# Score units of an attention layer merged, and a list order that counts changes of TensorE's tiling

**Trace summary.** How to read it: one execution, slowest core, us unless ns; L and a number is a source line. 1 busy time by engine, 2 the same in 40 slices (tenths; PEclk the granted TensorE clock), 3 DMA queues, 4 the chain that set the end, 5 groups by cost and what they waited for, 6 DMA issues and landing times.

```text
span 4018.3 us, 61587 instructions
## 1 busy us (share of the span) xinstructions
PE 3760.5 (94%) x19488; PEld 2328.4 (58%) x19488; DVE 3169.5 (79%) x6074; ACT 2658.1 (66%) x4142; POOL 2253.1 (56%) x1756
## 2 busy tenths in 40 slices
PE   7999998999999999998889999999999999999997
PEld 3656655656555565665555555565555656556564
DVE  3788999989999999999676775867758677695863
ACT  6778778777887878786345565565555655556555
POOL 4787998988999989998541321413214132141411
PEclk9999999999999999999799999999999999999999
DMA  4445554444555545555321222212222122131111
GB/s 154 125 149 168 157 164 150 156 159 154 169 159 169 157 150 162 167 167 170 124 88 36 73 73 65 75 47 72 65 65 78 52 73 65 57 96 58 57 46 28
DMA packets 251029, 442.07 MB, mean 110 GB/s; under 512 B 25860, under 2 KB 80596, under 8 KB 249812
## 3 DMA queue, kind: packets, MB, share of 16 engines
q1 hardware_dynamic: 250708, 438.14, 35.4%
HBM read 366.39 MB, written 69.21 MB: 108 GB/s over the span
## 4 chain that ended last, share of the span: by engine, by line
PE 52%; DVE 11%; ACT 7%; issue 6%; POOL 1%; DMA 1%; SPq 0%; DVEq 0%; ACTq 0%; POOLq 0%
PE ps L1521 6%; PE ps L1420 6%; PE ps L1529 6%; PE ps L1382 4%; PE ps L1401 4%; PE ps L1451 3%; PE ps L1457 3%; PE ps L1283 3%; PE ps L1333 2%; DVE ps L1921 2%; PE ps L1293 2%; DVE ps L1943 2%; PE ps L1462 1%; PE ps L1428 1%; PE ps L1277 1%
## 5 line engine op out<-in xcount | busy, mean ns | idle before, releaser
L2167 POOL TENSOR_TENSOR drive<-du,b_wide 128x1024 f32<-128x1024 f32 x512 | 1202.1, 2363 | 202.0 <-DVE held L1921 119.5
L2202 POOL TENSOR_SCALAR_AFFINE_SELECT exps<-exps 128x256 f32<-128x256 f32 x512 | 223.2, 439 | 1132.7 <-ACT exps L1546 1129.0
L1546 ACT ACTIVATE exps<-ps 128x1024 f32<-128x1024 f32 (+3 forms) x768 | 619.2, 810 | 341.8 <-PE ps L1401 318.9
L1546 ACT ACTIVATE ps<-delta,neg_a 128x512 f32<-128x512 f32 x1024 | 681.8, 685 | 151.1 <-DVE heavy L1899 137.0
L1943 DVE CUSTOM_DVE_ANT_0 ps<-ps,later 128x128 f32<-128x128 f32 (+3 forms) x1024 | 484.5, 512 | 219.5 <-PE ps L1382 209.8
L1333 PE MATMUL ps<-p_all,heavy 128*128 128x128 f32 x3072 | 443.0, 281 | 71.6 <-DVE heavy L1899 64.6
L1333 PEld LDWEIGHTS ps<-p_all,heavy 128*128 128x128 f32 x3072 | 364.4, 144 | 242.8 <-DVE heavy L1899 119.9
L1899 DVE TENSOR_TENSOR heavy<-c_wide,ps 128x512 f32<-128x512 f32 x704 | 468.1, 671 | 8.2 <-issue 4.1
L1921 DVE TENSOR_TENSOR_SCAN ps<-ps,carry,drive 128x512 f32<-128x512 f32 x352 | 441.6, 1273 | 32.5 <-ACT ps L1546 32.3
L1921 DVE TENSOR_TENSOR_SCAN ps<-ps,drive 128x512 f32<-128x512 f32 x352 | 420.3, 1214 | 49.9 <-ACT ps L1546 47.7
L1946 DVE TENSOR_REDUCE smax<-ps 128x2 f32<-128x1024 f32 x256 | 311.9, 1218 | 107.3 <-PE ps L1382 95.3
(11 more groups left out here) (197 smaller groups left out, 6568.7 us busy)
## 6 DMA issues: line engine op xcount, KB each, us to landing
b_wide<-bc_dram SPq DMA_DIRECT2D x512, 256.0 KB, 3.4
c_wide<-bc_dram SPq DMA_DIRECT2D x512, 256.0 KB, 3.5
stacks<-parts SPq DMA_DIRECT2D x192, 256.0 KB, 2.4
qs<-stacks SPq DMA_DIRECT2D x128, 192.0 KB
ks<-stacks SPq DMA_DIRECT2D x128, 192.0 KB, 4.3
x_row<-in_x SPq DMA_DIRECT2D x14, 1024.0 KB, 7.6
resid<-mix SPq DMA_DIRECT2D x9, 1024.0 KB, 5.4
x_row<-resid SPq DMA_DIRECT2D x9, 1024.0 KB, 5.4
```

The costliest lines, as they stand in the source:

```text
L1546: return nc.scalar.activation(out_, in_, func, **kw)
L2167: G.tensor_tensor(drive[:, g % DRIVE_SLOTS, :, :], du[:, e, :, :], wide(b_wide[:, g % B_SLOTS, :], MD), ALU.mult).then_inc(driven, 1)
```

**Starting point.**

| what | value |
|---|---|
| time, median of 3 runs | 4015.3 us (4014.3 to 4017.3) |
| span of the profiled execution | 4018.3 us |
| TensorE busy | 3760.5 us, 94% |
| VectorE busy | 3169.5 us, 79% |
| ScalarE busy | 2658.1 us, 66% |
| GpSimd busy | 2253.1 us, 56% |
| chain that ended last, by engine | TensorE 52%, VectorE 11%, ScalarE 7%, issue 6% |
| score matmuls, queries on partitions (L1382) | 322.0 us in 1536 |
| score matmuls, keys on partitions (L1401) | 312.0 us in 1536 |
| attention times values (L1420) | 313.0 us in 3072 |

**Reference program.**

```python
q, k, v = (qkv[:, :, 0], qkv[:, :, 1], qkv[:, :, 2])
scores = jnp.einsum('bihd,bjhd->bhij', q, k) * scale
causal = i[:, None] >= i[None, :]
scores = jnp.where(causal[None, None], scores, -jnp.inf)
attn = jax.nn.softmax(scores, axis=-1)
seq_out = jnp.einsum('bhij,bjhd->bihd', attn, v).reshape(Bx, Tx, Dx)
...
h = jnp.einsum('bsd,hd->bsh', x, W1) + scale * jnp.einsum('bsd,bhd->bsh', x, m1) + b1
h = jax.nn.gelu(h, approximate=False)
out = jnp.einsum('bsh,oh->bso', h, W2) + scale * jnp.einsum('bsh,boh->bso', h, m2) + b2
```

**Patch.** Per pair of heads the 12 "sm" units become 9 and the 12 "st" units become 10: narrow neighbours on the diagonal share one unit and one pair of banks. The matmuls, their columns and weights, the exponentials' columns and the columns that VectorE reads stay the same; ScalarE takes a merged unit in one instruction, VectorE reads it in the same pieces as before and gives the banks back after the last. The list scheduler gets new lengths for the units, a mode for each unit on TensorE, 0.1 us for each change of mode (TURN), a time for the first matmul after one or after idle time (FIRST), a priority that weighs start against tick (DRIFT), and a penalty for changing to score units while fewer than two are ready with bank pairs free (SHORT, RUN). Some spans over which projections and MLP are spread change too. Layer 0 keeps its lengths.

```diff
+MAX_UNITS = [[(3, 0)], [(2, 0), (0, 0)], [(1, 0), (5, 1)], [(4, 0)], [(5, 0)], [(6, 0)], [(7, 0)], [(7, 1)], [(6, 1), (4, 1)]]
+EXP_UNITS = [[(0, 0)], [(1, 0), (3, 0)], [(2, 0)], [(0, 1)], [(1, 1)], [(2, 1)], [(3, 1)], [(4, 1)], [(5, 1), (7, 1)], [(6, 1)]]
+OUT_UNITS = [((0, 1, 3, 2), 0), ((0, 1), 1), ((2, 3), 1), ((4, 5, 7, 6), 1)]
+CROSSED = [n for n, unit in enumerate(EXP_UNITS) if any(jt // TC == ch for jt, ch in unit)]
+FIRST_SMAX2 = min(n for n, unit in enumerate(MAX_UNITS) if any(it >= TC for it, _ in unit))
+LAST_EXP = [max(n for n, unit in enumerate(EXP_UNITS) if any((t, ch) in unit for t in tiles)) for tiles, ch in OUT_UNITS]
+TICKS = 12
...
+def places(unit, width_of):
+
+    out, at = [], 0
+    for one in unit:
+        out.append((one, at, width_of(*one)))
+        at += width_of(*one)
+    return out, at
 
...
-LENGTH = {"xt": 0.55, "qk": 1.8, "pa": 1.6, "pb": 1.35, "lt": 0.5, "jw": 0.6, "fw": 0.5, "fr": 0.5, "ms": 0.5,
-          "zt": 0.55, "wo": 1.8, "e1": 0.47, "e2": 0.47, "f1": 1.85, "o": 3.55}
+LENGTH = {"xt": 0.44, "qk": 1.72, "pa": 1.56, "pb": 1.22, "lt": 0.44, "jw": 0.89, "fw": 0.44, "fr": 0.44, "ms": 0.44,
+          "zt": 0.44, "wo": 1.72, "e1": 0.23, "e2": 0.23, "f1": 1.72, "o": 3.44}
...
-SPANS = {"early": (-40, -30), "late": (-24, 8), "second": (-12, 24), "mlp": (20, 74), "close": (4, 30)}
+SPANS = {"early": (-40, -27), "late": (-24, 8), "second": (1, 31), "mlp": (21, 74), "close": (4, 30)}
...
+def scores_length(unit, width_of):
+
+    return 0.02 + sum(max(0.107, width_of(*one) / 2400) for one in unit)
+
+
+def values_length(k):
+
+    widths = [exp_width(t, OUT_UNITS[k][1]) for t in OUT_UNITS[k][0]]
+    return 0.04 + max(sum(widths[0::2]), sum(widths[1::2])) / 600
...
-        for n, (it, ch) in enumerate(max_chunks()):
-            unit, width = ("sm", g, it, ch), max_width(it, ch)
-            add("p", unit, SCORES[width], first + n - LEAD,
-                ("s", "stack", g) if n == 0 else None)
-            add("v", unit, 0.18 + width / 492, first + n - LEAD, ("p",) + unit)
-        place["mt", g] = first + UNITS - LEAD
-        add("p", ("mt", g), 0.27, place["mt", g], ("v", "sm", g, NT - 1, NC - 1))
+        b, first = g // NG, g * TICKS
+        for n, unit in enumerate(MAX_UNITS):
+            tick = first + n * TICKS / len(MAX_UNITS) - LEAD
+            add("p", ("sm", g, n), scores_length(unit, max_width), tick, ("s", "stack", g) if n == 0 else None)
+            add("v", ("sm", g, n), sum(1.16 if it // TC > ch else 0.22 + max_width(it, ch) / 485 for it, ch in unit)
+                + (0.09 if n == len(MAX_UNITS) - 1 else 0), tick, ("p", "sm", g, n))
...
+MODES = {"sm": "rows", "st": "rows", "pv": "columns", "e1": "parts", "e2": "parts"}
+FIRST = {"whole": 0.107, "rows": 0.107, "columns": 0.03, "parts": 0.107}
+TURN, DRIFT = 0.1, 0.0800
+SHORT, RUN = 0.200, 2
+
+
+def mode_of(unit):
+
+    return MODES.get(unit[1], "whole") if unit[0] == "L1" else "whole"
...
+            first = None
+            waiting = sum(name[1] == "L1" and name[2] in ("sm", "st") for name in open_tasks[e]) if e == "p" else 0
             for name in open_tasks[e]:
                 start = max(ready[name], free[e])
                 if name in needs:
                     start = max(start, soonest[pool_of(name[1:])])
-                choice = (start, tasks[name][1], name)
-                if best is None or choice[:2] < best[:2]:
-                    best = choice
+                key = start
+                if e == "p":
+                    own = mode_of(name[1:])
+                    if own != mode:
+                        start = max(start, free[e] + TURN) + FIRST[own]
+                    elif name[1] == "L1" and start > free[e]:
+                        start += FIRST[own]
+                    if name[1] == "L1":
+                        key = start + DRIFT * (tasks[name][1] - LAYER1_FROM)
+                        if own == "rows" and mode != own:
+                            free_pairs = sum(from_when(one) <= start for one in choices["wide"])
+                            key += SHORT * max(0, RUN - min(free_pairs, waiting))
+                choice = (key, tasks[name][1], name, start)
+                if first is None or choice[:2] < first[:2]:
+                    first = choice
+            if first and (best is None or (first[3], first[1]) < best[:2]):
+                best = (first[3], first[1], first[2])
...
-                    it, ch = e[2], e[3]
                     both = claim(plan, e)
-                    if it == 0:
+                    if e[2] == 0:
                         pe.wait_ge(q_in[slot], loads(g, True))
                         pe.wait_ge(k_in[slot], loads(g, False))
-                    n = max_width(it, ch)
-                    for i in range(2):
-                        head = slice(i * 64, i * 64 + 64)
-                        last = mm(both[:, i * HALF:i * HALF + n], qs[head, slot, it * P:(it + 1) * P],
-                                  ks[head, slot, ch * HALF:ch * HALF + n], start=True, stop=True,
-                                  skip_group_check=True)
+                    for (it, ch), off, n in places(MAX_UNITS[e[2]], max_width)[0]:
+                        for i in range(2):
+                            head = slice(i * 64, i * 64 + 64)
+                            last = mm(both[:, i * HALF + off:i * HALF + off + n], qs[head, slot, it * P:(it + 1) * P],
+                                      ks[head, slot, ch * HALF:ch * HALF + n], start=True, stop=True,
+                                      skip_group_check=True)
...
-                    it, ch = e[2:]
-                    both = full(dve, plan, e).rearrange("p (i n) -> p i n", i=2)[:, :, 0:max_width(it, ch)]
-                    if g == 0 and it == 0:
+                    both = full(dve, plan, e).rearrange("p (i n) -> p i n", i=2)
+                    if g == 0 and e[2] == 0:
                         dve.wait_ge(setup1_a, 1)
                         dve.wait_ge(setup1_p, 2)
-                    if it == TC and ch == 0 and g:
+                    if e[2] == FIRST_SMAX2 and g:
                         dve.wait_ge(maxed, g)
-                    into = smax[:, h:h + 2, it:it + 1] if it < TC else smax2[:, :, it - TC, ch:ch + 1]
-                    if it // TC == ch:
-                        for i in range(2):
-                            last = V.tensor_tensor_reduce(both[:, i, :], both[:, i, :], later[:, HALF - max_width(it, ch):],
-                                                          1.0, -3.0e38, ALU.add, ALU.max, into[:, i, :])
-                    else:
-                        last = V.tensor_reduce(into[:, :, 0], both, AX_X, ALU.max)
+                    for (it, ch), off, n in places(MAX_UNITS[e[2]], max_width)[0]:
+                        part = both[:, :, off:off + n]
+                        into = smax[:, h:h + 2, it:it + 1] if it < TC else smax2[:, :, it - TC, ch:ch + 1]
+                        if it // TC == ch:
+                            for i in range(2):
+                                last = V.tensor_tensor_reduce(part[:, i, :], part[:, i, :], later[:, HALF - n:],
+                                                              1.0, -3.0e38, ALU.add, ALU.max, into[:, i, :])
+                        else:
+                            last = V.tensor_reduce(into[:, :, 0], part, AX_X, ALU.max)
```

More of the change, by code:

```diff
@@ L370, in layer0_tasks @@
     return tasks
[L373 to L380, removed]
 def max_width(it, ch):
@@ L393 @@
+FIRST_SMAX2 = min(n for n, unit in enumerate(MAX_UNITS) if any(it >= TC for it, _ in unit))
+LAST_EXP = [max(n for n, unit in enumerate(EXP_UNITS) if any((t, ch) in unit for t in tiles)) for tiles, ch in OUT_UNITS]
+TICKS = 12
+ROW = NG * TICKS
 PAIRS = B * NG
 RING_COLS = 4 * S + HALF
[L395 to L403, removed]
@@ L406 @@
-OUT_UNITS = [(jt, ch) for jt, ch in exp_chunks() if out_tiles(jt, ch)]
-OUTS = [(g, jt, ch) for g in range(PAIRS) for jt, ch in OUT_UNITS]
-OUT_OF = {(g, t, ch): n for n, (g, jt, ch) in enumerate(OUTS) for t in out_tiles(jt, ch)}
-def exps_plan():
[L413 to L421, removed]
+def places(unit, width_of):
[4 more added lines that the diff above has]
+    return out, at
@@ new lines, in exps_plan @@
+def exps_plan():
+    plan, at, out = {}, 0, []
+    for g in range(PAIRS):
+        for n, unit in enumerate(EXP_UNITS):
+            width = 2 * places(unit, exp_width)[1]
+            if at + width > RING_COLS:
+                at = 0
+            need = max([last for low, high, last in out[-24:] if low < at + width and at < high], default=0)
+            last = max(len(OUT_UNITS) * g + k + 1 for k, (tiles, ch) in enumerate(OUT_UNITS)
+                       if any((t, ch) in unit for t in tiles))
+            plan[g, n] = (at, width, need)
+            out.append((at, at + width, last))
+            at += width
@@ L422, in exps_plan, with exps_of @@
     return plan
 EXPS_AT = exps_plan()
-EXP_AT = {e: n for n, e in enumerate(EXPS)}
```

(117 more changed lines are left out.)

7 lines of the change are left out of this document (2 added, 5 removed).

**After the run.** New time over old: 0.9815, so faster.

The kernel takes 3937.2 us (median of 4 runs, 3933.9 to 3947.6) against 4014.8 us in the runs beside it: a ratio of 0.9815 with a 95% interval of 0.980 to 0.983, 78 us less. It is faster and inside the range given; the gain is about twice the 40 us that were forecast.

What follows compares the result with a forecast made beforehand. The prediction took TensorE to bound layer 1: 42 us gained by fewer runs, 6 us lost to bank holds, about cancelled by better lengths, so 4015 - 40 = 3975 us, with a range from 3930 to 4020 us.

Steps and rivals of the forecast that it cites:

- the fixed cost is paid per run and not per unit: TensorE's score units in layer 1: about 0.22 us beyond the columns is paid per run of one tiling.
- almost nothing: TensorE's score units in layer 1: what merging two units inside a run was claimed to bring by itself.
- each pair of heads would have 3 runs of score units fewer: Layer 1 on TensorE: from 12 runs to perhaps 9 per pair, 0.65 us per pair, 42 us in all.
- the price of a run, 0.22 us: TensorE in layer 1: the fixed time of a score run, 0.43 us less 0.21 us for 512 columns.
- longer holds and better lengths about cancel: Layer 1: merged units holding bank pairs cost 6 us, about cancelled by less TensorE idle time from better modelled lengths.
- The rival, waits of 1.2 us per pair for the maxima: Layer 1, TensorE waiting for VectorE: 77 us lost against 40 gained, ending at 4052 us; chance of slower 0.12.

**Why the prediction was right, and by half too small.**

The main cause: TensorE bounds layer 1, and it loses time each time that it goes from one tiling of its array to another. The change lets it do so 1355 times instead of 1735, and its busy time fell by 83.7 us (3760.5 to 3676.8) while its idle time stayed at 258 to 260 us. About 9 us of the 83.7 are a higher granted clock, and an estimated 75 us are less work, 0.20 us for each of the 380 changes. That a change of tiling costs TensorE time was shown directly: a 16-column matmul put inside 603 runs of score matmuls cost 42 us in all when it used 64 rows like its neighbours, and 165.5 us more when it used all 128, which adds 1206 changes, 0.14 us each (some 30 us of the 165.5 by a lower granted clock, 0.964 against 0.970). The Trainium skill says in "TensorEngine Tiling (Array Packing)", section "Key Properties", that changing the tiling mode drains TensorE. That a change costs time agrees with these 165.5 us; that a drain is the reason no run here shows.

Point by point:

- The step that the fixed cost is paid per run and not per unit held in the main. Inside a run two units of 384 and 128 columns cost no more than one of 512. With the units merged and the list as it was, 320 units but only 86 changes fewer, the kernel took 3997.1 us, 18.8 us less than before, where a cost per unit would have saved about 83 us. But its granted clock was lower (0.966 against 0.972), and with the time lost to the lower clock taken out (half of the busy time at it, as dense matmuls follow each other after 0.427 us there and after 0.216 us at the higher level) its busy time fell by an estimated 32 us, about twice what 86 changes are worth. So merging by itself brings more than the "almost nothing" of the prediction.
- The step that each pair of heads would have 3 runs of score units fewer held: 825 runs became 613, which is 3.3 for each of 64 pairs.
- The term that was mis-sized is the price of a run, 0.22 us. It was read between the start of a run of scores and the start of what follows, and charged once. But a run of scores between two pieces of whole-array work also adds a border to that work, and is paid there again. The timeline of the kernel after shows it for 8 matmuls of the MLP. The first piece has a change of tiling before and after it, the second has whole-array work on both sides:

```profile
2880.64 1.99 PE L1559 MATMUL ps<-xT_b,g 128*128 128x256 f32 x8
2882.57 0.50 PE L1439 MATMUL ps<-qs,ks 64*128 64x512 f32 x2
...
2907.37 1.89 PE L1559 MATMUL ps<-xT_b,g 128*128 128x256 f32 x8
2909.10 0.60 PE L1483 MATMUL ps<-p_all,xn 128*128 128x128 f32 x4
```

  From start to start the first takes 1.93 us and the second 1.73 us, which is 8 times 0.216 us. The same holds over the trace of before: a piece of 8 or 16 matmuls between runs of scores takes 0.20 us more than its matmuls (medians of 104 and 58 pieces), one with a change on one side alone takes 0.09 to 0.10 us more, and one with none takes no more. So a run set into whole-array work costs 0.20 us in itself and up to 0.20 us at the border that it adds, 0.20 us for each of its two changes. The measured fall in busy time is 83.7 us for 212 runs fewer, 0.39 us for a run, or 0.35 us with the clock taken out.
- Taken from start to start through the whole trace, without listed idle time and with the lower clock taken out, runs of scores fell from 482 to 428 us, attention times values stayed (284 and 285 us), and all other work fell from 2910 to 2885 us. Of the first fall, 53 us, 42 us are the 212 runs at the 0.20 us that a run without a listed wait costs beyond its columns. The prediction had 42 us for this part and met it, with 3 runs less per pair at 0.22 us where there were 3.3 at 0.20 us. It lacked the 25 us of the other work, which comes in 164 pieces fewer (605 to 441), the 11 us by which runs of scores fell beyond their count, and the clock.
- At 0.20 us, the price of clean borders, 380 changes are 76 us, beside the 75 us of busy time at equal clock; at the 0.14 us of the inserted changes they are 53 us. That the first figure fits so well is in part luck, as the two halves of the change alone don't keep to it: with the lower clock taken out the new list with the units apart saved 22 us of busy time for 249 changes fewer (50 us at 0.20 us), and merging under the old list 32 us for 86 (17 us). Waits for banks that the trace books as busy, longer in the one and shorter in the other, are a candidate; they weren't isolated.
- The step that longer holds and better lengths about cancel held in the sum: idle time moved by 1.7 us. But it came about otherwise. Merging alone left TensorE idle for 9 us less. Asking for longer runs is what made it wait: with the new list and the units apart it was idle for 56 us more. How the dense work is spread decides how much is given back: with the stretches over which projections and MLP are spread put back as before, the change kept its busy time of 3676.8 us but was idle for 37 us more, and took 3977.9 us instead of 3937.2. So about 40 of the 78 us depend on where the dense work is spread.
- The rival, waits of 1.2 us per pair for the maxima, didn't come about in this kernel. A loss by waits did come once the balance was moved: with units apart the new list made the kernel slower than before (4049.4 us), and with score units asked for in threes instead of twos it took 4001.6 us, 64 us more than the change (71 us more idle, mostly waiting for ScalarE ahead of the attention matmuls, and not for VectorE's maxima).

**What to carry to other kernels.**

Where a bound TensorE alternates between tilings, count its changes of tiling and price each at both sides of the border, in the short run and in the long work that it cuts. Merge small units that take the same scarce buffers before asking the order for longer runs: here the list alone lost 34 us, merging alone won 19 us (at a lower granted clock), and both together, with the dense work spread anew, won 78 us. Look at busy time, idle time and granted clock apart for each variant: a longer run saves the first and can cost the second, and the lower clock took from 86 us (the whole change) to 133 us (128-row matmuls inserted) of busy time in these kernels, an estimate.

**What the runs showed of the hardware.**

- Two changes of tiling around one 16-column matmul take 0.31 us in the timeline, and 0.14 us each over the kernel, while the matmul itself costs 0.07 us in its neighbours' tiling. Eight whole-array matmuls of 256 columns take 1.93 us from start to start with a change on both sides and 1.73 us with none.
- Inside a run a further score unit of 512 columns costs 0.23 us over one run of 0.43 us (medians in the timeline of before over 92 single units, 0.43 us, and 119 runs of two, 0.66 us), little more than its columns at 2.4 GHz, and a merged unit of 384 and 128 columns takes the same 0.43 us alone (median of 78 where only the merging was done).
- A whole-array matmul of 256 columns follows the one before it after 0.216 us at the higher granted clock and after 0.427 us at the lower (medians of 2338 and 37 in the trace of before). The mean granted clock goes with the kernel: 0.965 to 0.969 in the four runs of merging alone, 0.971 to 0.978 in those of before, 0.962 to 0.966 with 1206 changes inserted. Why wasn't tested.
- Busy time of TensorE seems to hold short waits: with units apart, 23 runs of five score units took 18.7 us more than their columns and 0.20 us each, without listed idle time.
